# First stacks copied by pairs of heads, feed-forward tiles eight units earlier, and a reordered last block, in a post-norm transformer layer on one core

### Which function is being tuned?

```python
q1, k1, q2, k2, v = (heads(x @ w.T) for w in (q1_w, k1_w, q2_w, k2_w, v_w))
attn1 = softmax(q1 @ k1.T / sqrt(32))
attn2 = softmax(q2 @ k2.T / sqrt(32))
out = (attn1 - lam * attn2) @ v                  # lam: one number a head
x = layernorm(x + merge_heads(out) @ o_w.T)
w1q, w3q, w2q = (ternary(w) for w in (w1, w3, w2))   # clip(round(w / s), -1, 1) * s, s = mean|w|
x = layernorm(x + (silu(x @ w1q.T) * (x @ w3q.T)) @ w2q.T)   # hidden size 1365
```

### What does the change do?

The copy of the first stacks is cut in two: heads 0 and 1 of all six jobs first, interleaved with the stores, and then heads 2 and 3, with the stores of the last two head jobs (v) among them. Units 0 and 1 wait for the first pair only, unit 2 for the second. The feed-forward tiles are based at unit 104 instead of 112, and the load of the first one is issued one unit ahead of its slot instead of three. In the last block the first two residuals, and one normalisation, go ahead of the product of the last unit's attention output with its factors on VectorE; the transposition of tile 2 goes ahead of the projection of tile 3; the first three hidden chunks are computed for three of the four tiles (`l_early`) while tile 3 is not ready and for tile 3 (`l_late`) afterwards, in three pairs of PSUM banks instead of two.

```diff
-TILE0 = 112
+TILE0 = 104
@@ scores
-        if n == 0:
-            pe.wait_ge(stack0_in[a], 144)
+        if n in (0, 2):
+            pe.wait_ge(stack0_in[a][n // 2], 144)
@@ last_hidden(pe, f, tokens)
+        if tokens == l_late:
             pe.wait_ge(l_y_lo_ok, QT)
+        elif tokens == l_early:
+            pe.wait_ge(l_y_lo_ok, QT - 1)
+            if f == 0:
+                pe.wait_ge(step[1], 2 * NTILE)
+                pe.wait_ge(o_lo_ok, NQ)
+            else:
+                pe.wait_ge(l_step, 3 if f == 1 else 2 * QT - 1)
         else:
-            pe.wait_ge(l_gate_ok, f - 1)
+            pe.wait_ge(l_gate_ok, f - 2)
@@ tensor_program
         last_flip(pe, 1)
+        last_flip(pe, 2)
         last_project(pe, 3)
-        last_flip(pe, 2)
+        last_hidden(pe, 0, l_early)
         last_flip(pe, 3)
-        for f in range(FC):
-            last_hidden(pe, f)
+        last_hidden(pe, 1, l_early)
+        last_hidden(pe, 2, l_early)
+        for f in range(3):
+            last_hidden(pe, f, l_late)
+        for f in range(3, FC):
+            last_hidden(pe, f, slice(0, QB))
@@ vector_tail
-        last_residual(dve, 0)
-        last_residual(dve, 1)
-        last_normalise(dve, 0, 0)
@@ vector_program
+            if u in (UNITS + 3, UNITS + 4):
+                last_residual(dve, u - UNITS - 3)
             vector_take(dve, u - 1)
+            if u == UNITS + 4:
+                last_normalise(dve, 0, 0)
@@ load_first_stack(sp, p, pair)
+        heads = slice(2 * pair, 2 * pair + 2)
         for slot, lo in enumerate(parts):
-            sp.dma_start(stack[slot * DH:(slot + 1) * DH, :, a, tokens].bitcast(F32),
-                         qk[0, m, lo, 0:P, tokens].rearrange("(h d) t -> d h t", h=G)).then_inc(stack0_in[a], 16)
+            sp.dma_start(stack[slot * DH:(slot + 1) * DH, heads, a, tokens].bitcast(F32),
+                         qk[0, m, lo, pair * 2 * DH:(pair + 1) * 2 * DH, tokens].rearrange("(h d) t -> d h t", h=2)).then_inc(stack0_in[a][pair], 16)
@@ sync_program
-        for p in range(HEAD_JOBS):
+        for p in range(6):
             store_job(sp, p)
-            if 1 <= p <= 6:
-                load_first_stack(sp, p - 1)
+            if p:
+                load_first_stack(sp, p - 1, 0)
+        load_first_stack(sp, 5, 0)
+        for p in range(6):
+            load_first_stack(sp, p, 1)
+            if p in (0, 3):
+                store_job(sp, 6 + p // 3)
@@
-                if u == out_slot(t) - 3:
+                if u == out_slot(t) - (3 if t else 1):
                     load_tile(sp, t)
```

More of the change, by code:

```diff
@@ L303, in main_block @@
     o_lo_ok = sem("a_o_lo_ok")
-    stack0_in = [sem(f"a_stack0_in{a}") for a in range(2)]
+    stack0_in = [[sem(f"a_stack0_in{a}{k}") for k in range(2)] for a in range(2)]
     lam_in = sem("a_lam_in")
@@ L374, in main_block @@
     l_flip_bank = [4, 5]
-    l_hidden_banks = [(6, 7), (2, 3)]
-    l_down_bank = [0, 1, 4, 5]
+    l_hidden_banks = [(6, 7), (0, 1), (2, 3)]
+    l_early = slice(0, (QT - 1) * P)
+    l_late = slice((QT - 1) * P, QB)
+    l_down_bank = [4, 5, 2, 3]
     def gate_width(g):
@@ L566, in last_flip, with last_hidden @@
         last.then_inc(l_flipped, 1)
-    def last_hidden(pe, f):
-        if f == 0:
+    def last_hidden(pe, f, tokens):
+        if tokens == l_late:
             pe.wait_ge(l_y_lo_ok, QT)
[L571 to L574, removed]
+        elif tokens == l_early:
[5 more added lines that the diff above has]
+                pe.wait_ge(l_step, 3 if f == 1 else 2 * QT - 1)
         else:
-            pe.wait_ge(l_gate_ok, f - 1)
+            pe.wait_ge(l_gate_ok, f - 2)
         for m in range(2):
@@ L580, in last_hidden @@
                 for c in range(KC):
-                    last = nc.tensor.matmul(psum[:, l_hidden_banks[f % 2][m], :], ffn.w13[:, m, c, f * P:(f + 1) * P], yp[:, c, :],
-                                            start=k == 0, stop=k == 2 * KC - 1)
+                    last = nc.tensor.matmul(psum[:, l_hidden_banks[f % 3][m], tokens], ffn.w13[:, m, c, f * P:(f + 1) * P],
+                                            yp[:, c, tokens], start=k == 0, stop=k == 2 * KC - 1)
                     k += 1
-            last.then_inc(l_hidden, 1)
+            if tokens != l_early:
+                last.then_inc(l_hidden, 1)
     def last_down(pe, tt):
@@ L748, in last_tanh @@
             act.wait_ge(l_gate_half, f - 1)
-        nc.scalar.activation(tail.th[:, f % 2, :], psum[:, l_hidden_banks[f % 2][0], :], ACT.Tanh, scale=facs[:, 0:1]).then_inc(l_tanhed, 1)
+        nc.scalar.activation(tail.th[:, f % 2, :], psum[:, l_hidden_banks[f % 3][0], :], ACT.Tanh, scale=facs[:, 0:1]).then_inc(l_tanhed, 1)
     def last_gate_hi(act, f):
@@ L990, in last_gate @@
             dve.wait_ge(l_g_lo_ok, f - 1)
-        nc.vector.scalar_tensor_tensor(tail.gated[:, f % 2, :], tail.th[:, f % 2, :], 1.0, psum[:, l_hidden_banks[f % 2][0], :],
+        nc.vector.scalar_tensor_tensor(tail.gated[:, f % 2, :], tail.th[:, f % 2, :], 1.0, psum[:, l_hidden_banks[f % 3][0], :],
                                        ALU.add, ALU.mult).then_inc(l_gate_half, 1)
@@ L994, in last_gate @@
         dve.wait_ge(l_gate_half, f + 1)
-        nc.vector.scalar_tensor_tensor(tail.gated[:, f % 2, :], tail.gated[:, f % 2, :], GSCALE, psum[:, l_hidden_banks[f % 2][1], :],
+        nc.vector.scalar_tensor_tensor(tail.gated[:, f % 2, :], tail.gated[:, f % 2, :], GSCALE, psum[:, l_hidden_banks[f % 3][1], :],
                                        ALU.mult, ALU.mult).then_inc(l_gate_ok, 1)
@@ L1010, in vector_tail @@
         last_y_lo(dve, 0)
+        last_y_lo(dve, 1)
         last_normalise(dve, 0, 2)
-        last_y_lo(dve, 1)
+        last_y_lo(dve, 2)
         last_residual(dve, 3)
-        last_y_lo(dve, 2)
         last_normalise(dve, 0, 3)
@@ L1178, in wait_for_stores, with load_first_stack @@
             sp.wait_ge(stored[r], 32 * len(range(r, needed + 1, 2)))
-    def load_first_stack(sp, p):
+    def load_first_stack(sp, p, pair):
         _, _, m, tb = JOBS[p]
```

### What does the profiler show before the change?

The page is one execution under the profiler, slowest core; times in us unless marked ns, Lnnn a source line. Parts: engine busy times, 40 slices in busy tenths (PEclk is TensorE's granted clock), DMA queues, the critical chain, the costliest instruction groups (busy, mean ns, idle before and its releaser), DMA issues.

```text
span 1307.5 us, 30455 instructions
## 1 busy us (share of the span) xinstructions
PE 1200.7 (92%) x11434; PEld 943.2 (72%) x11434; DVE 1005.9 (77%) x1857; ACT 1015.3 (78%) x2009; POOL 977.1 (75%) x649
## 2 busy tenths in 40 slices
PE   9699899899989999778999999999999999999798
PEld 7477687789767777556777777777777777777543
DVE  2478687887979889676888888888888888888433
ACT  3478687877878878787988988989989889899231
POOL 1388687767878878797888888888888888887122
PEclk9799899999989999899999999999999999999899
DMA  8668869676694875935261707161717172421200
GB/s 257 180 207 227 245 185 255 198 195 181 192 259 159 240 223 176 304 85 131 67 142 52 184 18 179 58 162 50 176 44 162 46 164 73 120 67 46 86 1 33
DMA packets 134178, 190.50 MB, mean 146 GB/s; under 512 B 14096, under 2 KB 74512, under 8 KB 133648
## 3 DMA queue, kind: packets, MB, share of 16 engines
q1 hardware_dynamic: 134032, 188.55, 53.0%
HBM read 133.83 MB, written 54.66 MB: 144 GB/s over the span
## 4 chain that ended last, share of the span: by engine, by line
PE 44%; DVE 17%; issue 12%; DMA 10%; ACT 9%; SPq 6%; POOL 1%; ACTq 0%; DVEq 0%; POOLq 0%
PE psum L433 9%; DVE nmax L805 9%; PE psum L420 9%; PE psum L477 8%; DMA k_st<-qk_parts 7%; PE psum L446 6%; SPq L1200 4%; PE psum L527 4%; ACT mixT L639 3%; PE psum L581 3%; ACT e L631 3%; PE psum L502 2%; DMA qk_parts<-p_out_hi 2%; PE psum L591 1%; DVE f_half_gate L891 1%
## 5 line engine op out<-in xcount | busy, mean ns | idle before, releaser
L805 DVE TENSOR_REDUCE nmax<-psum 128x1 f32<-128x1024 f32 x512 | 623.6, 1218 | 123.9 <-PE psum L433 121.8
L631 ACT ACTIVATE e<-psum,nmax 128x1024 f32<-128x1024 f32 x512 | 574.0, 1121 | 184.5 <-DVE nmax L805 180.4
L1082 POOL TENSOR_TENSOR e<-e 128x1024 f32<-128x1024 f32 x254 | 604.0, 2378 | 21.1
L1079 POOL TENSOR_SCALAR e<-e,coef 128x1024 f32<-128x1024 f32 x254 | 285.3, 1123 | 208.3 <-DVE coef L816 207.3
L433 PE MATMUL psum<-k_st,q_st 96*128 96x512 f32 x1024 | 369.0, 442 | 61.5 <-DMA k_st<-qk_parts 27.3
L446 PE MATMUL psum<-ident,e 128*128 128x128 f32 x2048 | 313.3, 275 | 0.6 <-ACT mixT L639 0.6
L639 ACT ACTIVATE mixT<-psum 128x512 f32<-128x512 f32 x512 | 307.0, 600 | 4.8 <-PE psum L446 4.8
L446 PEld LDWEIGHTS psum<-ident,e 128*128 128x128 f32 x2048 | 248.8, 142 | 84.6 <-issue 23.4
L433 PEld LDWEIGHTS psum<-k_st,q_st 96*128 96x128 f32 x1024 | 168.2, 192 | 118.1 <-ACT e L631 38.9
L477 PE MATMUL psum<-mixT,v_st 128*32 128x128 f32 x4096 | 126.7, 276 | 2.5
L477 PEld LDWEIGHTS psum<-mixT,v_st 128*32 128x32 f32 x4096 | 109.3, 111 | 15.4 <-DVE f_g_lo L901 8.1
(11 more groups left out here) (109 smaller groups left out, 1265.8 us busy)
## 6 DMA issues: line engine op xcount, KB each, us to landing
k_st<-qk_parts SPq DMA_DIRECT2D x192, 256.0 KB, 6.2
q_st<-qk_parts SPq DMA_DIRECT2D x180, 128.0 KB, 4.6
q_raw<-in_wff SPq DMA_DIRECT2D x48, 352.0 KB, 4.0
qk_parts<-p_out_lo SPq DMA_DIRECT2D x64, 256.0 KB, 3.7
qk_parts<-p_out_hi SPq DMA_DIRECT2D x64, 256.0 KB, 4.0
p_w_raw<-in_w SPq DMA_DIRECT2D x40, 256.0 KB, 4.4
v_st<-v_rows SPq DMA_DIRECT2D x16, 512.0 KB, 4.1
w_ternary<-q_tern SPq DMA_DIRECT2D x24, 176.0 KB, 4.4
```

The costliest lines, as they stand in the source:

```text
L631: nc.scalar.activation(e[:, n % E_RING, a, :], score_bank[a].rearrange("p b k -> p (b k)"), ACT.Exp, bias=nmax[:, a, n % 2:n % 2 + 1], acc ...
L805: nc.vector.tensor_reduce(nmax[:, a, n % 2:n % 2 + 1], score_bank[a], axis=AX.XY, op=ALU.max, negate=True).then_inc(maxed[a], 1)
L1079: nc.gpsimd.tensor_scalar(e[:, n % E_RING, 1, :], e[:, n % E_RING, 1, :], coef[:, n % SUMS:n % SUMS + 1], 1.0, ALU.mult, ALU.mult).then_in ...
L1082: nc.gpsimd.tensor_tensor(e[:, n % E_RING, 0, :], e[:, n % E_RING, 0, :], e[:, n % E_RING, 1, :], ALU.add).then_inc(blended_pool, 1)
```

### How fast was the old version?

| what | us |
|---|---|
| median of three runs | 1306.84 |
| the profiled execution, its own time | 1309.25 |
| its span | 1307.5 |
| PE busy | 1200.7 (92%) |
| ACT busy | 1015.3 (78%) |
| DVE busy | 1005.9 (77%) |
| POOL busy | 977.1 (75%) |
| DMA queue 1, share of 16 engines | 53.0% |
| last block, start of a chunk's tanh to that of the next | 3.45 (1253.28 to 1256.73) |

### What did the forecast say?

It named three limits: first stacks' copies at the start, side work among the units, a dependent chain behind them. Terms 3 - 1 + 3.5 + 3 = 8.5 us gave 1298.0 us, range 1291 to 1304 with 8 chances in 10.

### Faster or slower?

About level: a run takes 0.37% less time than it did.

Twenty runs of the changed kernel have a median of 1303.78 us (1297.80 to 1309.37), twenty of the kernel before 1308.58 us (1304.01 to 1312.07). The ratio is 0.9963, with a 95% interval of 0.9950 to 0.9977: the kernel is faster by 0.37%, (1 - 0.9963) x 1308.58 = 4.8 us, and by 3.0 to 6.5 us by the interval. The forecast was 8.8 us (1306.84 to 1298.0).

The account below looks back on a forecast made before the run.

Parts of the forecast that it names:

- the reordered last block: From the last projection's end to the end of chunk 2, about 16 us become about 13: 3 us of gain.
- the start: First stacks' copies: second half's first score some 6 us sooner, part lost to unit 2's copies and queued weights; 3 us gain.
- the tiles: Feed-forward tiles at 104: 3.5 us won behind the units, 1 us lost at the first load, work among units cancelling.
- the first tile's load: Among the units, it comes just ahead of its use, behind a step's stacks: 1 us of loss allowed.
- The first part: Behind the units, tile 11's second matrix no longer delays the last product with v: 3.5 us counted of 5.3.
- The cancelling: Among the units, side work makes eight units at 104 heavier and the last eight lighter, with no net cost.
- its first step: At the start, half of the copied bytes go behind, so the second half's first score comes some 6 us sooner.
- The first three chunks for three of the four tiles: In the last block they fill the 5.9 us gap before the hidden layer: three quarters of 3.45 us each, 7.8 us.
- The last tile's own chunks: In the last block they stream short columns and reload all weights: half a full chunk each, 5 us.
- The strongest way to the other side: Queued weights stall ScalarE in unit 0 by some 5 us, the tile's load holds TensorE at unit 98 as long: about 1308 us.

### Why was the prediction right in direction and wrong in size?

The main cause first. The kernel became faster by 4.8 us (ratio 0.9963) because two of the three edits pay and the third does not. Run alone against the kernel before, the copies by pairs of heads won 3.5 us (ratio 0.9973), the reordered last block 5.2 us (0.9960), and the shift of the feed-forward tiles nothing that can be measured (1.0007, 0.9988 to 1.0027). The forecast was 8.8 us. Its sum of 3 for the start, 3 for the reordered last block and 3.5 - 1 for the tiles gives 8.5; the other 0.3 has no term.

A unit here is one head by 128 queries, numbered 0 to 255, and tile 11 is the last feed-forward tile that runs among the units.

- **The tiles, forecast a gain of 2.5 us, measured none: this is the step that failed.** The forecast counted 3.5 us for taking tile 11's second matrix out of the way of the last product with v, 1 us of loss for the first tile's load, and let the work among the units cancel: eight units at 104 heavier, the last eight lighter. The first part holds: from the last exponential to the last product with v it is 10.1 us instead of 14.45 (1208.11 to 1218.23, 1206.96 to 1221.41). The cancelling does not. The second matrix left the last block and went among the units, where TensorE is busy for 93% of the time, and the sum had no cost for it there. From unit 96 to unit 255 the kernel with the tiles alone takes 683.6 us instead of 678.3, 5.3 us more, and its trace has 264 matmuls of second matrices there instead of 242, with 5.42 us more of TensorE's time. It loses 10 us from unit 96 to unit 112 (78.0 us instead of 68.0) and gets 4.7 back by unit 255. That the 22 matmuls are the reason for the loss rests on these counts and their size; no run took that matrix alone out of the units.
- **The first tile's load, forecast 1 us of loss, measured 0.3 to 2.4.** It holds TensorE 7.68 us at unit 98. With the projection two slots later that wait went, but a wait of 5.65 us for the step's stack stood in its place, which the kernel before has too (4.34 us). From unit 96 to unit 255 that kernel took 683.3 us, three kernels with the late load 683.6 to 685.7, a range hardly wider than executions with the same work differ by. Its gain over the kernel before was 8.1 us instead of 4.8, with intervals that overlap. So the wait looks larger in the chain than it is worth.
- **The start, forecast 3 us, measured 3.5: the sum was right, its first step too small.** The forecast said that half of the copies would go behind and the first score of the second half come some 6 us sooner (it was 11 us: 46.78 to 35.76), and that part of this would be lost again, because unit 2 needs the other half and ScalarE needs the sixth matrix's weights, queued behind all copies. More was won than that and more lost again: ScalarE waits 8.87 us for the weights. With these loads issued ahead of the second half the wait went, unit 5 came 4.5 us sooner, and the kernel took 1296.57 us, 9.9 less than before.
- **The reordered last block, forecast 3 us, measured 5.2: the mechanism was right, its size too small.** From the end of the last projection to the fourth hidden chunk it is 11.9 us instead of 18.0, where the forecast had about 13 instead of 16. The first three chunks for three of the four tiles were put at 7.8 us and took 9.0. The last tile's own chunks were put at 5 us and took 2.9: their matmuls of 128 columns follow each other every 56 ns (44 from 1240.44 to 1242.90), although each loads new weights. The other part is the clock in the kernel before. Ahead of its first chunk it leaves TensorE idle for 2.94 and 1.42 us with only a transposition between, and the chunk's first matmuls run at a granted clock of 0.50, 1.2 GHz, four in 1.89 us. That chunk takes 5.2 us (1242.69 to 1247.89), the next two 3.46 each, and the forecast had put all three at 3.45. After, TensorE is busy across that stretch and is granted 1.00, 2.4 GHz.

The timeline of TensorE in the kernel before, the last transposition ahead of the chunks, its second chunk and its fourth:

```profile
1240.19 1.09 PE L565 MATMUL psum<-ident,l_y 128*128 128x128 f32 x4 [2.94 <-DVE l_y L978]
...
1247.89 1.03 PE L581 MATMUL psum<-l_y_hi,f_w 128*128 128x512 f16 x4
...
1254.80 1.03 PE L581 MATMUL psum<-l_y_hi,f_w 128*128 128x512 f16 x4
```

Stretches of the kernel before and then of the changed one (window, length, busy time and count of PE, PEld, DVE, ACT and POOL, granted clock of TensorE, DMA share, GB/s):

```profile
1239.50:1246.20 6.70, 4.59 (x13) 1.99 (x14) 1.24 (x2) 0.60 (x1) 0.00 (x0) 0.50 0.00 0
```

```profile
1231.40:1240.40 9.00, 8.25 (x53) 4.99 (x51) 2.80 (x6) 0.60 (x1) 0.74 (x2) 1.00 0.00 0
```

The Trainium skill, page "TensorE: Matmul & The Clock Gate", section "Back-to-back issue gap", puts a sustained stream of weight loads and matmuls of 128 columns at about 81 ns each, and a single gap without the loads at about 56. The last tile's chunks in this trace have 56 ns with a weight load for each matmul, so here the measurement decides. By the page's figure their 48 matmuls would have taken an estimated 48 x 0.081 = 3.9 us.

The parts alone add up to 3.5 + 5.2 - 0.9 = 7.8 us, close to the forecast's sum, but by luck: the tiles were 3.4 us too high there and the last block 2.2 too low. The whole measured 4.8. The three parts have intervals of 2.2 to 2.6 us to either side, so whether 3 us are lost when the edits come together or the difference is noise stays open. Without the tiles' shift the changed kernel took 1301.08 us, 7.3 less than before. The gap of 2.5 us between that and the changed kernel has the sign that this account of the tiles gives, but the intervals (0.9925 to 0.9962 and 0.9950 to 0.9977) overlap, so whether the shift costs 2.5 us in this company or nothing stays open. That it wins 2.5 us is refuted by the kernel with the tiles alone (a gain of at most 1.6 us by its interval).

The strongest way to the other side, ScalarE held by the weights and TensorE by the load for 5 us each, was half right: both waits came, of 8.87 and 7.68 us, but each in place of another wait, and together they did not turn the result.

### What carries over to other kernels?

Work moved from an exposed end into a stretch whose engine is busy has to be paid there: write it into the sum once as a gain and once as a cost, and only the difference of the two prices is left. When a large transfer is cut so that its first half comes sooner, look at what is issued behind the second half and is needed before it; here moving three weight loads was worth about as much as the cut (9.9 us won instead of 4.8, where the cut alone won 3.5). And a wait of 7.68 us at one place was worth 2.4 us at most, with another wait of 4 to 6 us behind it. Look also at which of the copies behind one wait the engine reads: the last to land here was a residual that the waiting product does not read, though no run split that wait.

### What did the runs show of the hardware that was not expected?

The same kernel varies by about 1% from run to run: 1297.80 to 1309.37 us in twenty runs, 1304.01 to 1312.07 before. With one profile of each, the traces' difference (11.5 us) was more than twice that of the medians. The part that was luck can be placed: at unit 96 the changed kernel's trace is 6.3 us ahead of before, where three others with the same start are 1.7 (the copies by pairs of heads alone; the changed kernel with its first output projection two slots later) and 3.9 (the changed kernel without the shift); and its last projection ran 3.0 us at a granted clock of 1.00, where the kernel with the first output projection later has 4.5 us at 0.65 in the same code.

The stretch of that last projection in the changed kernel (window, length, busy time and count of PE, PEld, DVE, ACT and POOL, granted clock, DMA share, GB/s):

```profile
1228.40:1231.40 3.00, 3.00 (x16) 2.26 (x14) 0.69 (x1) 0.60 (x1) 0.00 (x0) 1.00 0.02 5
```

And in the kernel with the first output projection later:

```profile
1231.70:1236.20 4.50, 4.50 (x14) 3.36 (x15) 0.26 (x1) 0.00 (x0) 0.00 (x0) 0.65 0.00 0
```

In front of both, TensorE had idled 2.65 us and done one transposition; in the second trace it then idled 1.10 us more for the projection's data. There the projection took 1.5 us more, at a lower granted clock. These are two executions; that the later landing is the cause is not shown.
